# Last stage of a graph-network kernel: wide weighting and division, a bias row, work moved to GpSimd and ScalarE, a new step order

### What is the reference?

```python
a = exp(a - amax[edge_dst]); a = a / (segment_sum(a, edge_dst)[edge_dst] + 1e-12)
ns = segment_sum(vs * a[..., None], edge_dst).reshape(n, 64)          # 8 heads of 8
nv = segment_sum(vv * a[..., None, None], edge_dst).reshape(n, 32, 3) # 8 heads of 12
ps, pv = ns @ proj_ws + proj_bs, einsum('nud,uk->nkd', nv, proj_wv)
x = node_input + merge(ps, pv)
s2, v2 = eq_ln(x, ...)
fs, fv = (s2 @ f1_ws + f1_bs) * a0, einsum(v2, f1_wv) * a0
sc, fv = silu(fs[:, :128]), fv * sigmoid(fs[:, 128:])
os_, ov = (sc @ f2_ws + f2_bs) * a0, einsum(fv, f2_wv) * a0
out = layernorm(node_input + (x + merge(os_, ov)))
```

### What does the change do?

Only the last stage is changed, and `run_rounds`, which may now run steps more than one round behind. Per lane step:

- The weighting is 2 VectorE instructions over both halves in place of 6; the copy of the 8 probabilities moves to ScalarE, which also copies the node attribute aside (`copy_probs`).
- The division is 2 VectorE instructions in place of 4. It leaves a column of ones in `mean`, and `proj_s` has the bias as row 65, so `add_bias` (2 VectorE instructions) is gone.
- `double` moves from VectorE to GpSimd.
- The closing normalisation moves from VectorE to ScalarE (`finish`); VectorE works out its offset (`offset_out`).
- A load waits for the last readers of its buffers (masks, weighting, copies, doubling) in place of `ffn_added`.
- 4 filler matmuls take the place of 16. `part` is 7.6 in place of 10.60, and the list of begins is new; its last step begins at 62.28 in place of 36.8. There are two sets of lane semaphores in place of one.

```diff
-    for step, n, behind in mine:
-        if not behind:
-            steps[step](n, 0)
-    with eng.Fori(0, (rounds - 1) // together) as k:
+    deep = max([1] + [behind for step, n, behind in mine])
+    for i in range(deep):
+        for step, n, behind in mine:
+            if behind <= i:
+                steps[step](n, i - behind)
+    with eng.Fori(0, (rounds - deep) // together) as k:
...
-    part = 10.60
-    order = [("load", 0.0), ("copy_keys", 1.35), ("mask", 3.0), ("keep_busy0", 4.56), ("weigh", 4.85),
...
-             ("out_merge", 33.15), ("out_widen", 33.45), ("out_roots", 33.75), ("finish", 36.0),
-             ("scatter", 36.8)]
-    fill = [(3, 0, 7), (0, 1, 3), (0, 1, 2), (1, 0, 4)]
+    part = 7.6
+    order = [("copy_keys", 1.23), ("weigh", 3.4), ("mask", 4.11), ("load", 4.22), ("copy_probs", 4.43),
+             ("add_up", 6.04), ("copy_sums", 6.61), ("add_eps", 7.39), ("invert", 7.93), ("divide", 8.29),
+             ("keep_busy", 9.33), ("turn_mean", 11.02), ("copy_turned", 12.12), ("project", 15.03),
+             ("add_projected", 15.39), ("measure", 15.61), ("merge", 16.13), ("square", 18.95), ("widen", 19.24),
+             ("roots", 19.48), ("root_attr", 19.97), ("normalize", 21.67), ("scale", 22.91), ("ffn_turn", 23.43),
+             ("double", 23.5), ("ffn_copy", 25.35), ("hidden", 27.49), ("activate", 27.72), ("gates", 29.33),
+             ("ffn_out", 30.97), ("residual", 34.32), ("out_measure", 34.62), ("out_merge", 34.63),
+             ("out_widen", 35.34), ("out_roots", 35.57), ("offset_out", 37.45), ("finish", 42.25),
+             ("scatter", 62.28)]
...
-                sp.wait_ge(t["dve"][n], count_at(t, i, "dve", "ffn_added"))
+                sp.wait_ge(t["dve"][n], count_at(t, i, "dve", "masked"))
+                sp.wait_ge(t["dve"][n], count_at(t, i, "dve", "weighted"))
+                sp.wait_ge(t["act"][n], count_at(t, i, "act", "probs_copied"))
+                sp.wait_ge(t["pool"][n], count_at(t, i, "pool", "doubled"))
...
+            def double(n, i):   # GpSimd
+                p.wait_ge(t["dve"][n], count_at(t, i + 1, "dve", "x"))
+                p.wait_ge(tf["dve"][n], count_at(tf, i, "dve", "ffn_added"))
+                p.tensor_tensor(u[:, n, :, :], xp[:, n, :, :], kept_x3(n), ALU.add).then_inc(t["pool"][n], 1)
...
             def weigh(n, i):
-                for j in range(J):
...
-                    ins = v.tensor_copy(e["msg"][:, n, j, F:M], p_row[:, k, :])
+                for at, width in ((0, 8), (S, 12)):
+                    o = slice(at, at + HEADS * width)
+                    ins = v.tensor_tensor(e["msg"][:, n, :, o].rearrange("p j (h k) -> p j h k", h=HEADS),
+                                          rows[:, own, o].rearrange("p j (h k) -> p j h k", h=HEADS),
+                                          p.broadcast_to([P, J, HEADS, width]), ALU.mult)
...
-            def add_bias(n, i):
-                v.tensor_copy(base[:, n, :, S:F], kept_x3(n)[:, :, S:F])
-                one(v.tensor_tensor(base[:, n, :, 0:S], kept_x3(n)[:, :, 0:S],
-                                    w["proj_b"][0:P, :].unsqueeze(1).broadcast_to([P, J, S]), ALU.add), n)
...
+            def offset_out(n, i):   # VectorE
+                v.scalar_tensor_tensor(out_offset[:, n, :].unsqueeze(2), ffn["y_moments"][:, n, :, 0:1], -1.0,
+                                       ffn["y_root"][:, n, :].unsqueeze(2), ALU.mult, ALU.mult)
...
+            def copy_probs(n, i):   # ScalarE
+                act.activation(attr_now[:, n, :].unsqueeze(2), rows[:, own, ATTR:ATTR + 1], ACT.Copy)
+                act.activation(e["msg"][:, n, :, F:M], p_row[:, own, :], ACT.Copy).then_inc(t["act"][n], 1)
+
+            def finish(n, i):   # ScalarE
+                act.wait_ge(scattered[n], 16 * J * i + 16)
+                for j in range(J):
+                    ins = act.activation(res[:, n, j, :], ffn["y"][:, n, j, :], ACT.Identity,
+                                         bias=out_offset[:, n, j:j + 1], scale=ffn["y_root"][:, n, j:j + 1])
...
+            def fill(n, i):   # TensorE
+                pe.wait_ge(t["act"][n], count_at(t, i + 1, "act", "sums_copied"))
+                for _ in range(4):
+                    pe.matmul(banks[2 * n + 1][:, 384:512], w["ident"][:, :], w["ident"][:, :], start=True, stop=True)
```

More of the change, by code:

```diff
@@ L77, in run_rounds @@
     mine = [(step, n, behind) for step, n, behind in staggered(order, part, lanes) if step in steps]
-    for step, n, behind in mine:
-        if not behind:
-            steps[step](n, 0)
-    with eng.Fori(0, (rounds - 1) // together) as k:
+    deep = max([1] + [behind for step, n, behind in mine])
[4 more added lines that the diff above has]
+    with eng.Fori(0, (rounds - deep) // together) as k:
         for more in range(together):
             for step, n, behind in mine:
[L84 to L87, removed]
+                steps[step](n, k * together + (deep + more - behind))
+    for i in range(rounds, rounds + deep):
+        for step, n, behind in mine:
+            if i - behind < rounds:
+                steps[step](n, i - behind)
 def bank_turns(order, part, lanes, ways, ring):
@@ L1559, in attention_weights @@
         "ln1_w0 ln1_b0 ln1_w1 msrc_ws msrc_wv mdst_ws mdst_bs mdst_wv rw1 rb1 rg1 rbe1 rw2 rb2 rg2 rbe2 rw3 roff "
-        "lin_ws lin_bs lin_wv alpha_dot proj_ws proj_wv").split()}
+        "lin_ws lin_bs lin_wv alpha_dot proj_ws proj_bs proj_wv").split()}
     for name, shape in (("src_s", [S + 1, 128]), ("dst_s", [S + 1, 128]), ("src_v", [V, V]), ("dst_v", [V, V]),
@@ L1596, in attention_weights @@
     rw1 = raw("rw1", [64, 64], (every, g["rw1"]))
-    proj_s = raw("proj_s", [S, S], (every, g["proj_ws"]))
+    proj_s = raw("proj_s", [S + 1, S], (slice(0, S), g["proj_ws"]), (slice(S, S + 1), g["proj_bs"].unsqueeze(0)))
     for name, src in (("lin_4", thrice(g["lin_ws"][S:S + U, :])),
@@ L1643, in _ @@
             v.tensor_copy(w["rw1"][0:64, :], rw1[:, :])
-            v.tensor_copy(w["proj_s"][0:S, :], proj_s[:, :])
+            v.tensor_copy(w["proj_s"][:, :], proj_s[:, :])
             v.tensor_scalar(w["rw2"][0:64, :], rw2[:, :], 0.5, None, ALU.mult)
@@ L2309, in attention_nodes @@
     probs_view = probs.rearrange("(t p) h -> p t h", p=P)
-    t = lane_steps(sem, "dest",
[L2311 to L2314, removed]
-    part = 10.60
-    order = [("load", 0.0), ("copy_keys", 1.35), ("mask", 3.0), ("keep_busy0", 4.56), ("weigh", 4.85),
[L2318 to L2324, removed]
-             ("out_merge", 33.15), ("out_widen", 33.45), ("out_roots", 33.75), ("finish", 36.0),
-             ("scatter", 36.8)]
@@ new lines, in attention_nodes @@
+    done = {"pe": {"add_up": "summed", "turn_mean": "turned", "project": "projected"},
+            "act": {"copy_probs": "probs_copied", "copy_sums": "sums_copied", "copy_turned": "turned_copied"},
+            "dve": {"mask": "masked", "weigh": "weighted", "add_eps": "denominator", "invert": "inverse",
+                    "divide": "divided", "add_projected": "x"},
+            "pool": {"copy_keys": "keys", "double": "doubled"}}
+    done_ffn = {"pe": {"ffn_turn": "ffn_turned", "hidden": "ffn_hidden", "ffn_out": "ffn_out"},
+                "act": {"scale": "ffn_scaled", "ffn_copy": "ffn_copied", "activate": "ffn_activated",
+                        "finish": "out_normed"},
+                "dve": {"measure": "ffn_measured", "merge": "ffn_merged", "square": "ffn_squared",
+                        "widen": "ffn_widened", "root_attr": "ffn_attr", "normalize": "ffn_normed",
+                        "gates": "ffn_gated", "residual": "ffn_added", "out_measure": "out_measured",
+                        "out_merge": "out_merged", "out_widen": "out_widened", "offset_out": "out_offset"},
+                "pool": {"roots": "ffn_root", "out_roots": "out_root"}}
@@ L2329, in attention_nodes @@
+    t = lane_steps(sem, "dest",
+                   **{k: [done[k][step] for step, begin in order if step in done[k]] for k in done})
+    tf = lane_steps(sem, "dest_ffn",
+                    **{k: [done_ffn[k][step] for step, begin in order if step in done_ffn[k]] for k in done_ffn})
     rows_loaded = [sem(f"dest_rows_loaded_lane{n}") for n in range(LANES)]
@@ L2335, in attention_nodes @@
     inverse = sb("dest_inverse", [P, LANES, J, HEADS])
-    mean = sb("dest_mean", [P, LANES, J, F])
-    base = sb("dest_base", [P, LANES, J, F])
+    mean = sb("dest_mean", [P, LANES, J, F + 1])
+    attr_now = sb("dest_attr_now", [P, LANES, J])
+    out_offset = sb("dest_out_offset", [P, LANES, J])
     xp = sb("dest_xp", [P, LANES, J, F])
@@ L2340, in attention_nodes, with kept_x3 @@
     res = sb("dest_res", [P, LANES, J, F])
+    def kept_x3(n):
+        return rows[:, J * n:J * n + J, X3:X3 + F]
     with nc.Block() as block:
@@ L2345, in load @@
             def load(n, i):
-                sp.wait_ge(t["dve"][n], count_at(t, i, "dve", "ffn_added"))
```

(115 more changed lines are left out.)

### What does the profiler show before the change?

How to read it: one execution, slowest core, us unless ns; L and a number is a source line. 1 busy time by engine, 2 the same in 40 slices (tenths; PEclk the granted TensorE clock), 3 DMA queues, 4 the chain that set the end, 5 groups by cost and what they waited for, 6 DMA issues and landing times. The chain is left out here.

```text
span 9597.2 us, 237267 instructions
## 1 busy us (share of the span) xinstructions
PE 8263.7 (86%) x58323; PEld 7546.5 (79%) x58323; DVE 8046.9 (84%) x40247; ACT 4432.2 (46%) x16907; POOL 5281.6 (55%) x6608
## 2 busy tenths in 40 slices
PE   7999999999997999788886888857787877579998
PEld 7999999999996888667665777747777777468887
DVE  7999999999997888788886888858888888767776
ACT  5888888888884333233232333312222222122222
POOL 4666666666666777655554555544444444223433
PEclk9999999999998999899998999978888888789999
DMA  3444444444442333222222222211111111111111
GB/s 99 140 139 141 137 142 137 141 138 141 138 141 74 77 78 77 66 68 67 68 67 61 56 57 57 57 36 41 40 39 39 40 40 39 32 46 54 54 53 47
DMA packets 1015946, 758.99 MB, mean 79 GB/s; under 512 B 459288, under 2 KB 975596, under 8 KB 1015166
## 3 DMA queue, kind: packets, MB, share of 16 engines
q1 hardware_dynamic: 737918, 458.36, 18.0%
q0 software_dynamic: 164352, 162.20, 7.0%
q10 hardware_dynamic: 112896, 130.11, 3.8%
HBM read 362.07 MB, written 393.72 MB: 79 GB/s over the span
## 5 line engine op out<-in xcount | busy, mean ns | idle before, releaser
L131 PE MATMUL bank<-ident 128*128 128x128 f32 x10000 | 1471.1, 296 | 97.2 <-PEq L895 59.3
L131 PEld LDWEIGHTS bank<-ident 128*128 128x128 f32 x10000 | 1408.6, 212 | 147.4 <-issue 59.8
L748 ACT ACTIVATE nodes_x<-nodes_z 128x161 f32<-128x161 f32 x2352 | 983.6, 422 | 283.4 <-DVE nodes_z L672 281.0
L1215 POOL DMA_INDIRECT table<-edge_new,edge_into_now x600 | 734.7, 1225 | 560.9 <-issue 510.6
L826 PE MATMUL bank<-self_v,nodes_v_t 128*128 128x98 f32 x4704 | 979.1, 290 | 0.0
L1183 POOL DMA_INDIRECT edge_rows<-table,edge_ends_now x416 | 523.2, 1258 | 598.7 <-DVE edge_carry L1068 532.9
L824 PE MATMUL bank<-self_s,nodes_s_t 128*128 128x65 f32 x4704 | 838.0, 260 | 3.8 <-ACT nodes_v_t L738 3.5
L672 DVE SCALAR_TENSOR_TENSOR nodes_z<-bank,nodes_z 128x162 f32<-128x162 f32 x2352 | 795.2, 379 | 48.0 <-PE bank L826 36.9
L824 PEld LDWEIGHTS bank<-self_s,nodes_s_t 128*128 128x128 f32 x4704 | 746.9, 192 | 39.1 <-issue 10.0
L1449 ACT ACTIVATE edge_sums<-bank 125x163 f32<-125x163 f32 x600 | 151.2, 304 | 1282.3 <-PE bank L1537 1282.3
L826 PEld LDWEIGHTS bank<-self_v,nodes_v_t 128*128 128x128 f32 x4704 | 718.7, 193 | 0.0
(11 more groups left out here) (496 smaller groups left out, 29524.1 us busy)
## 6 DMA issues: line engine op xcount, KB each, us to landing
table<-nodes_z SPq DMA_DIRECT2D x784, 164.0 KB, 1.8
nodes_z<-rows SPq DMA_DIRECT2D x392, 164.0 KB, 2.7
table<-nodes_z ACTq DMA_DIRECT2D x392, 164.0 KB, 2.8
out<-nodes_res ACTq DMA_DIRECT2D x392, 160.0 KB, 1.8
nodes_v_t<-x_t SPq DMA_DIRECT2D x392, 96.0 KB, 2.1
edge_dst_row<-dst SPq DMA_DIRECT2D x300, 122.1 KB
ordered<-edge_new SPq DMA_DIRECT2D x200, 160.2 KB
edge_rows<-ordered SPq DMA_DIRECT2D x200, 160.2 KB
```

The source lines that it names most:

```text
L131: pe.matmul(banks[2 * ((n + lead) % LANES) + odd][:, 0:128], w["ident"][:, :], w["ident"][:, :], start=True, stop=True)
L748: ins = act.activation(x3[:, k, :], z[:, l + 1, k, 0:X], ACT.Square, bias=z[:, l + 1, k, MEAN:MEAN + 1], scale=-1.0, accum_out=total[:, l, ...
L1215: p.indirect_dma_start(target, bass.IndirectOffsetOnAxis(ap=e["into_now"][:, k:k + 1], axis=0), e["new"][:, n, j, :], None, bounds_check=n ...
```

### How long did it take before?

| what | before |
|---|---|
| median of 3 runs | 9604.85 us |
| profiled execution, its own time | 9598.94 us |
| its span | 9597.2 us |
| mean granted TensorE clock | 0.948 |
| TensorE busy, whole span | 8263.7 us (86%) |
| VectorE busy | 8046.9 us (84%) |
| ScalarE busy | 4432.2 us (46%) |
| GpSimd busy | 5281.6 us (55%) |

### What happened to the run time?

The changed kernel took 9235.88 us, the median of 4 runs (9222.64 to 9241.81), beside 9601.72 us for the kernel before (9598.28 to 9606.73).

A forecast was written before the change was run, and what follows sets the result against it. TensorE was to bound the last stage's lane step at 7.4 us, 8.0 with waits. From 9605 us, 99 x (11.12 - 8.0) = 309 us saved and 20 us given back make 9316 us, range 9265 to 9390.

The forecast's parts named there:

- ring of waits: Last stage: normalisation on VectorE, scatters, root, division, turning, projection and back to VectorE set the 11.12 us lane step.
- The scatter, with the root behind it: On GpSimd, scatters hold 2.79 us and the root behind them takes 1.06 us; scattering much later cuts the ring.
- VectorE falls from 8.3 to 6.8 us: VectorE's work per lane step, after doubling 0.40, normalisation 0.6, bias pass 0.4 and wide instructions perhaps 0.3 us leave it.
- GpSimd needs 6.5 us: GpSimd per lane step: 4.5 us of work, the doubling at an estimated 0.8 and issue gaps, together about 6.5 us.
- ScalarE stays under 5: ScalarE's work in a lane step of the changed last stage stays under 5 us.
- TensorE bounds: TensorE sets the changed lane step: 6.5 us of real work plus four fillers of 0.22 us, 7.4 us.
- With waits that the order does not hide I expect 8.0 us: Changed lane step in the last stage: TensorE's 7.4 us plus unhidden waits, 8.0 us expected.
- the old plan of 10.60 us came out 5% long: Support for 8.0 us: the old plan said 10.60 and gave 11.12 us; 5% over 7.6 is also 8.0.
- The deeper pipeline gives back about 20 us: A last-stage pipeline some 25 us deeper costs a little less than 20 us of the saving.
- The way to slower: With fewer fillers TensorE idles, its clock falls to about 0.6, 7.4 us become 12.3, kernel about 9744 us; slower 0.03.

### Why was the prediction wrong in its size?

The main cause of the 366 us is the new step order, which ended a ring of waits between the engines, with fewer fillers as its condition. With VectorE's work put back and only the new order and 4 fillers kept, the kernel took 9353.06 us: 251 us of the gain. With all the new work in the old order it took 9650.11 us, 45 us more than the kernel before. Fewer fillers alone brought 26 us in the old order (9578.4 us), while in the new one sixteen in place of four cost 245 us (9480.95 us). Taking work off VectorE is worth 117 us, but only in the new order, and up to some 50 us of these (0.5 us a lane step) belong to the earlier place that the normalisation has in the run with the old work. The new waits of the loads and the second set of lane semaphores are not the cause by themselves: the run of 9650.11 us had them too.

- **A ring of waits, and no engine's work, set the old lane step of 11.12 us: right.** The chain of work that ended last goes over TensorE, VectorE and GpSimd, 2 to 3% of the span each. Taking twelve fillers (2.7 us by their rows) out of the old kernel shortened the lane step by 0.27 us only, and VectorE's relief in the old order did not shorten it at all.
- **The scatter, with the root behind it, holds that ring: right, but a part.** Moving the scatter alone, with 4 fillers, brought the lane step from 10.92 to 10.17 us and the kernel from 9578.4 to 9506.82 us, about 0.3 of the 225 us of the new order at equal work.
- **VectorE falls from 8.3 to 6.8 us, GpSimd needs 6.5 us, ScalarE stays under 5: near, for VectorE by luck.** In 68 lane steps of the changed kernel VectorE is busy 6.9 us each, GpSimd 5.4 us besides 1.4 us ahead of its scatters, ScalarE 4.0 us. The loads that the forecast takes off VectorE add up to 1.7 us, which leaves 6.6 us and not 6.8. And the 6.9 us hold time in which VectorE is held up by GpSimd: with 16 fillers, where its closing offset and its masks are not held up, VectorE is busy 6.27 us a lane step.
- **TensorE bounds, at 6.5 us of work and four fillers, 7.4 us: the number is near, "bounds" does not hold by itself.** The run with 16 fillers puts its work at 6.26 us and its list with four at 7.16 us, of a lane step of 7.34. But the chain of work that ended last in the changed kernel lies on GpSimd (4% of the span, TensorE 1%), whose list is as full: 5.4 us busy, 1.4 us ahead of the scatters, and 0.46 us for VectorE's variance, an exchange that the forecast's 6.5 us left out. Without fillers, with 0.9 us less on TensorE, the lane step rose to 7.55 us, so TensorE's list is not the only limit.
- **"With waits that the order does not hide I expect 8.0 us": wrong, and this is the step that failed.** The forecast set 0.6 us a lane step aside for waits on top of TensorE's 7.4 us. The measured lane step is 7.34 us, within 0.2 us of TensorE's list of 7.16 us, and TensorE is busy 99%: the order hides nearly all. 0.66 us over 99 lane steps is 65 us of the 80 that the forecast was off. The support for it, that the old plan of 10.60 us came out 5% long, so 7.6 us would too, failed with it: the new plan came out 3% short, so the excess of one order did not carry over to another.
- **The deeper pipeline gives back about 20 us: near, at 14 us,** as far as a remainder of two traces shows it. The rest of the 80 us is mostly these 6 and the old lane step, read as 11.12 us from one distance where the average over the stretch is 11.19 (7 us).
- **The way to slower, TensorE's clock falling with fewer fillers: did not happen.** The granted clock is 1.00 in the stretch, with four fillers and also with none. In the old order, whose idle time is longer, it fell to 0.97 with four fillers (0.99 with the scatter later) and to 0.92 with the new work.

### What carries over to other kernels?

Sum up each engine's own list for one step; where the largest sum is well under the step, look for the ring of waits. In this kernel taking work off an engine brought nothing until the order of the steps was changed. Under the new order the step came down close to the fullest lists: forecast it from those, with the exchanges between engines that stand inside a list, and do not carry the old order's excess over into the new one. Fillers that were nearly free in idle time cost almost their full length here (0.21 us of 0.22) once their engine had none.

### What did the runs show of the hardware?

A VectorE instruction can be held for as long as one on GpSimd runs. The closing offset, 125x2 elements, took 0.67 us in the changed kernel's timeline, from 8910.67 to 8911.34 us, while GpSimd's doubling ran from 8910.45 to 8911.31 us; with 16 fillers, where the two do not meet, it averages 146 ns. A 125x250 mask that averages 344 ns in the kernel before averaged 964 ns where the doubling fell on it, with the changed work in the old order. The page "SBUF — State Buffer" of the Trainium skill, in its section on SBUF's two separate sides, says that VectorE and GpSimd share a pair of ports as an exclusive lock, so that whichever comes second waits for the other's whole instruction, where the VectorE instruction has two inputs in SBUF and the GpSimd one reads SBUF, or where VectorE is in a two-port mode. The trace agrees for the offset, which has two inputs in SBUF: 0.67 us for 146 ns.

The 125x125 mask, with one input, averages 476 ns beside the scatters of the changed kernel and 280 ns in the kernel before. In which mode VectorE ran the masks no run here shows. Moving work to GpSimd was thus not free for VectorE here: where it fell in the order decided what it held up.
